# A weight stream of a decoder layer, issued by one engine or by two in turn

## The chip, the cores and the metric

The kernel runs on the 8 cores of one Trainium2 chip. Each core handles one of the 8 batch rows and reads its own copy of all weights; the cores exchange nothing. The metric is the device time in microseconds of the slowest core. Before the change it was 134.91 us (median of 3 runs, 134.66 to 135.16).

## The reference, cut to what matters

One layer of a decoder on x (8 x 128 x 512): a first mixing step, a cross attention over a second sequence, and a feed-forward step, each behind a layer norm and added to x.

```python
def _L0_attn_ref(x, w1, w2, b2, sparse_mask):
    attn = jnp.einsum('ds,td->st', w1, w2) * sparse_mask
    y = jnp.einsum('bds,st->bdt', x, attn) + b2
    return jax.nn.gelu(y, approximate=False)

def _L0_xattn_ref(hidden_states, key_value_states, attention_mask, position_bias, ln_weight, w_q, w_k, w_v, w_out):
    x = _rmsnorm(hidden_states, ln_weight)                 # 128 x 512
    h_q = (x @ w_q.T).reshape(b, lq, H, DH)                # H = 32 heads of DH = 128
    h_k = (key_value_states @ w_k.T).reshape(b, lk, H, DH)
    h_v = (key_value_states @ w_v.T).reshape(b, lk, H, DH)
    score = jnp.einsum('bqhd,bkhd->bhqk', h_q, h_k) + position_bias[None]
    ...                                                    # mask, softmax, mask
    attn = jnp.einsum('bhqk,bkhd->bqhd', score, h_v).reshape(b, lq, H * DH)
    return hidden_states + attn @ w_out.T

x = x + _L0_attn_ref(_layernorm(x), ...)
x = x + _L0_xattn_ref(_layernorm(x), ctx_4096, mask_BxSxS2_bk0, ...)
x = x + _L0_ffn_ref(_layernorm(x), ...)                    # weight, bias and low-rank adapters
```

The four matrices w_q, w_k, w_v and w_out of the cross attention have 4096 x 512 values each, 8 MB in float32, 32 MB together. They are most of what a core reads.

## The kernel before

The four large matrices are cut into 32 chunks of 1 MB, each four heads of one matrix (kinds k, q, v, o; chunk k3 holds heads 12 to 15 of w_k). `stream_order` (L40) lists them in the order in which TensorE uses them: k0, k1, q0, k2, q1, v0, k3, q2, v1, o0, k4, and so on to q7 (number 26), v6 (27), o5 (28), v7 (29), o6 (30), o7 (31). The chunks pass through a ring of 12 slots in SBUF (`weights`; RING = 12); chunk n lies in slot n % 12. Each slot has a semaphore that says that its chunk has landed, and one semaphore for all, `chunk_used`, counts the chunks that TensorE is done with.

SyncE issues every large transfer, one behind the other on one DMA queue (L223 to L252): the weights of the mixing step (w_sb) with x between them, the mask sp_mask, the small ctx_tail, ffn_w, chunk 0, bias_tail, and chunks 1 to 31. From chunk 12 on it first waits until the chunk that held the slot is used (L238). The last two chunks, o6 and o7, come in quarters of 256 KB with semaphores of their own (L245). ScalarE issues only eight small transfers at the start, on its own queue (L333 to L340).

The mask of this input leaves only the last 32 keys to look at, so the attention runs by the plan `fast`: 8 units of four heads, one chunk of each kind per unit. For unit u TensorE projects the keys (L684), multiplies the query weights by the turned keys (L719, the q chunk), turns the result (L574), and forms the scores (L780). VectorE and ScalarE make the softmax (L529 to L540 and L385). The scores are turned (L760), and the values (L684, the v chunk) times w_out (L719, the o chunk) are added up in PSUM (L735). The v and o work of a unit comes two units after its k and q work. The program order on TensorE is fixed by the loop from L750 on; nothing is chosen at run time but the branch between the plans `fast` and `full`.

The last section (L797 to L836) takes o6 and o7 in quarters, adds them up, and goes over to the feed-forward step (L647, L656), the final norm, and two stores of the result (L251).

Of the kernel before, what the change touches and what calls it, by code (L numbers as in the profile page):

```python
# [32 lines left out]
RING = 12  # L33
# [6 lines left out]
def stream_order(chunks):  # L40


    order = [("k", 0)]
    for n in range(chunks + 2):
        order += [(kind, m) for kind, m in (("k", n + 1), ("q", n), ("v", n - 1), ("o", n - 2)) if 0 <= m < chunks]
    return order


def build(nc, x, keep_mask, w12, sparse_mask, b2, chunks, ctx_tail, ctx_all, bias_tail, bias_all, ln_weight,
# [8 lines left out]
    ORDER = stream_order(CHUNKS)  # L58
# [6 lines left out]
    with ExitStack() as ctx:  # L65
        def sb(name, shape, dt=F32):
            return ctx.enter_context(nc.sbuf_tensor(name, shape, dt))

        def sem(name):
            return ctx.enter_context(nc.semaphore(name))  # L70


        weights = sb("weights", [P, RING, CHUNK])
# [74 lines left out]
        weights_in = [sem(f"weights_in{i}") for i in range(RING)]  # L148
# [19 lines left out]
        chunk_used = sem("chunk_used")  # L168
# [18 lines left out]
        def cols(c):  # L187
            return slice(c * P, (c + 1) * P)

        def half_of(i):  # L190
            return slice(i * (D // 2), (i + 1) * (D // 2))
# [8 lines left out]
        def place(kind, n):  # L200
            return ORDER.index((kind, n))

        def f32(ap):
            return ap.bitcast(F32)

        def new_chunk(plan, u):

            return u // plan.per_chunk if 0 <= u < plan.units and u % plan.per_chunk == 0 else None
# [14 lines left out]
        @block.sync  # L223
        def _(sp):
            def load_w12(c):
                sp.dma_start(w12_sb[:, c].rearrange("p m t -> p (m t)"), w12[c]).then_inc(w12_in[c], 16)

            load_w12(0)
            sp.dma_start(x_rows[:], x).then_inc(x_in, 16)
            for c in range(1, DC):  # L230
                load_w12(c)
            sp.dma_start(sp_mask[:], sparse_mask.rearrange("(c p) t -> p c t", p=P)).then_inc(sp_in, 16)
            sp.dma_start(ctx_tail_sb[:].rearrange("p c k -> p (c k)"), ctx_tail).then_inc(ctx_in, 16)
            sp.dma_start(ffn_w[:].rearrange("p c t -> p (c t)"), ffn_weight).then_inc(ffn_w_in, 16)
            for n in range(len(ORDER)):
                if n >= RING:

                    sp.wait_ge(chunk_used, n - RING + 1)  # L238
                if n < len(ORDER) - 2:
                    sp.dma_start(weights[:, n % RING, :], chunks[n]).then_inc(weights_in[n % RING], 16)  # L240
                else:

                    for c in range(DC):
                        quarter = slice(c * D, (c + 1) * D)
                        sp.dma_start(weights[:, n % RING, quarter],  # L245
                                     chunks[n][:, quarter]).then_inc(last_in[n - len(ORDER)][c], 16)
                if n == 0:
                    sp.dma_start(bias_of[fast], bias_tail).then_inc(bias_in, 16)
            for i in range(2):
                sp.wait_ge(result_done, i + 1)  # L250
                sp.dma_start(out[:, half_of(i)], result[:, half_of(i)]).then_inc(out_stored, 16)  # L251
            sp.wait_ge(out_stored, 32)  # L252
# [79 lines left out]
        def _(act):  # L332
# [11 lines left out]
            act.activation(norm_rows[:], x_rows[:], ACT.Identity, bias=shift_x, scale=rstd_x).then_inc(x_normed, 1)  # L344
            act.wait_ge(x_turn_done, 1)
            act.copy(x_turned[:].rearrange("p c t -> p (c t)"), turn_ps[:]).then_inc(x_turn_copied, 1)
            act.wait_ge(spread_done, 1)
            act.copy(ffn_bias_rows[:], spread_ps[:]).then_inc(spread_copied, 1)
            act.wait_ge(y_done, 1)
# [15 lines left out]
            def attention(plan):  # L365
                if plan is full:
                    act.dma_start(ctx_all_sb[:].rearrange("p c k -> p (c k)"), ctx_all).then_inc(full_ctx_in, 16)
                    act.dma_start(bias_of[full], bias_all).then_inc(full_bias_in, 16)
                width = plan.per_chunk * P

                for u in range(plan.units + plan.lag - 1):
                    v = u - plan.lag
                    n = new_chunk(plan, v)
                    if n is not None:
                        act.wait_ge(v_turn_done, n + 1)
                        act.copy(v_turned[:, n % 2, 0:plan.per_chunk, :].rearrange("p j t -> p (j t)"),
                                 v_ps[:, 0:width]).then_inc(v_turn_copied, 1)
                    if 0 <= u - 1 < plan.units:
                        act.wait_ge(prob_turn_done, u)
                        act.copy(prob_turned[:, (u - 1) % plan.prob_slots, :], prob_turn_ps[:, 0:P]).then_inc(prob_turn_copied, 1)  # L380
                    if u < plan.units:
                        act.wait_ge(g_turn_done, u + 1)
                        act.copy(g_turned[:], g_turn_ps[:]).then_inc(g_turn_copied, 1)  # L383
                        act.wait_ge(s_shifted, u + 1)
                        act.activation(score[:], score[:], ACT.Exp).then_inc(exp_done, 1)  # L385
                    n = new_chunk(plan, v + 1)
                    if n is not None:
                        act.wait_ge(v_done, n + 1)
                        act.copy(v_rows[:, 0:width], v_ps[:, 0:width]).then_inc(v_copied, 1)
                    if 0 <= v < plan.units - 2:  # L390
                        act.wait_ge(vo_done, v + 1)
                        act.copy(vo_rows[:], vo_ps[:]).then_inc(vo_copied, 1)  # L392


                n = new_chunk(plan, plan.units - 1)
                for w in range(2):
                    for c in (0, 2):
                        act.wait_ge(last_vo_done, DC * w + c + 1)
                        act.copy(vo_rows[:, cols(c)], last_vo_ps[c][:, cols(c)]).then_inc(last_vo_copied[c], 1)
                        if n is not None and (w, c) == (0, 0):  # L400
                            act.wait_ge(v_turn_done, n + 1)
                            act.copy(v_turned[:, n % 2, 0:plan.per_chunk, :].rearrange("p j t -> p (j t)"),
                                     v_ps[:, 0:width]).then_inc(v_turn_copied, 1)

            general = branch(act)
            with act.If(general):
                attention(full)
            with act.Else():
                attention(fast)
# [503 lines left out]
```

## Time and profile before

The rows are read from the slowest core, number 3.

| what | value |
|---|---|
| median of 3 runs | 134.91 us |
| the profiled execution | 134.29 us |
| its span on core 3 | 132.5 us |
| spans of the 8 cores | 130.6 to 132.5 us |
| TensorE busy (matmul) | 101.9 us, 77% |
| VectorE, ScalarE, GpSimd busy | 41.8, 27.9, 13.8 us |
| SyncE's DMA queue (q1) | 38.87 MB, 88.9% of 16 engines' span |
| ScalarE's DMA queue (q10) | 0.22 MB, 0.8% |

The span runs from the first to the last instruction of the program on that core; the device time of the same execution is 1.8 us longer. Matmuls and weight loads overlap, and the ends of matmuls are modelled. A wait is put down to what ended last before the instruction could start. Times of rows are from the start of the span.

### The profile page before, as it was taken

The numbers are of one execution on the slowest core, as the hardware profiler recorded it, in microseconds if no ns is written. First come the engines' busy times: TensorE is split into PE (matmuls) and PEld (weight loads), VectorE is DVE, ScalarE is ACT, GpSimd is POOL, SyncE is SP. The second block draws the span as 40 slices with busy tenths as digits, with TensorE's granted clock in tenths as the row PEclk, the third lists the DMA queues.
The fourth block names the chain that finished last, engine by engine and source line by source line (L and its number), as shares of the span: only waits on it lengthen the run. The fifth ranks groups of instructions, "written<-read, shape, count | busy, mean of one in ns | idle before, by whom it ended". The sixth has DMA issues, their size and how long they took to land.

```text
span 132.5 us, 2347 instructions; the slowest of 8 cores (130.6 to 132.5 us)
## 1 busy us (share of the span) xinstructions
PE 101.9 (77%) x978; PEld 61.0 (46%) x978; DVE 41.8 (32%) x119; ACT 27.9 (21%) x69; POOL 13.8 (10%) x30
## 2 busy tenths in 40 slices
PE   0599999999405776969698998886349968778991
PEld 0244543443204414828274947655123927354590
DVE  0400345066940102345353232525002132501152
ACT  0320101052460001021322132321100132132320
POOL 3030000006686000000000000000000000000050
PEclk9999999999995555599999999999975799999998
DMA  3986999999999999999999999999999999999202
GB/s 105 281 251 191 305 320 304 341 349 329 331 326 366 326 356 344 336 339 336 341 336 344 317 341 331 341 329 319 346 324 344 336 341 339 283 254 292 81 0 79
DMA packets 8162, 39.28 MB, mean 296 GB/s; under 512 B 1394, under 2 KB 1778, under 8 KB 4180
## 3 DMA queue, kind: packets, MB, share of 16 engines
q1 hardware_dynamic: 7440, 38.87, 88.9%
q10 hardware_dynamic: 708, 0.22, 0.8%
q8 instruction: 9, 0.15, 0.4%
q14 instruction: 5, 0.04, 0.1%
HBM read 38.82 MB, written 0.26 MB: 295 GB/s over the span
## 4 chain that ended last, share of the span: by engine, by line
PE 47%; DMA 38%; issue 7%; DVE 4%; ACT 1%; DVEq 0%
DMA weights<-chunk 35%; PE bank L581 12%; PE bank L684 8%; PE bank L719 6%; PE bank L574 4%; PE bank L780 3%; DMA w_sb<-w 3%; PE bank L600 3%; PE bank L611 3%; PE bank L606 3%; DVE g_rows L512 2%; PE bank L735 2%; ACT g_turned L383 1%; PE bank L595 1%; PE bank L656 1%
## 5 line engine op out<-in xcount | busy, mean ns | idle before, releaser
L684 PE MATMUL bank<-weights,ctx_tail_sb 128*32 128x128 f32 x512 | 20.2, 302 | 10.1 <-issue 7.7
L684 PEld LDWEIGHTS bank<-weights,ctx_tail_sb 128*32 128x32 f32 x512 | 15.4, 120 | 15.1 <-issue 13.3
L581 PE MATMUL bank<-w_sb 128*128 128x512 f32 x32 | 16.2, 666 | 4.7 <-DMA w_sb<-w 4.7
L719 PE MATMUL bank<-weights,k_turned 128*32 128x512 f32 x64 | 10.8, 732 | 3.1 <-DMA weights<-chunk 3.1
L581 PEld LDWEIGHTS bank<-w_sb 128*128 128x128 f32 x32 | 6.7, 216 | 12.6 <-issue 7.9
L719 PE MATMUL bank<-weights,v_turned 128*32 128x128 f32 (+1 forms) x112 | 9.7, 417 | 3.4 <-DMA weights<-chunk 3.3
L780 PE MATMUL bank<-g_turned,q_turned 128*128 128x128 f32 x64 | 9.8, 302 | 2.1 <-ACT g_turned L383 2.1
L735 PE MATMUL bank<-prob_turned,vo_rows 128*128 128x128 f32 x64 | 11.0, 304 | 0.3 <-ACT vo_rows L392 0.3
L324 POOL TENSOR_TENSOR x_lo<-x_turned,x_hi 128x256 fp32r<-128x256 f32 x2 | 1.5, 736 | 85.0 <-ACT x_hi L416 85.0
L780 PEld LDWEIGHTS bank<-g_turned,q_turned 128*128 128x128 f32 x64 | 8.7, 211 | 3.0 <-ACT g_turned L383 1.8
L735 PEld LDWEIGHTS bank<-prob_turned,vo_rows 128*128 128x128 f32 x64 | 9.1, 209 | 1.8 <-issue 1.2
L529 DVE TENSOR_TENSOR score<-bank,bias_tail_sb 128x128 f32<-128x128 f32 x8 | 2.3, 292 | 22.9 <-PE bank L780 22.9
L512 DVE COPY g_rows<-bank 128x512 f32<-128x512 f32 x8 | 5.5, 691 | 11.8 <-PE bank L719 11.8
L574 PE MATMUL bank<-ident,g_rows 128*128 128x128 f32 x32 | 6.2, 323 | 3.5 <-DVE g_rows L512 3.5
L383 ACT COPY g_turned<-bank 128x512 f32<-128x512 f32 x8 | 4.7, 586 | 19.3 <-PE bank L574 19.3
L496 DVE COPY k_rows<-bank 128x128 f32<-128x128 f32 x8 | 2.3, 290 | 15.0 <-PE bank L684 15.0
L385 ACT ACTIVATE score<-score 128x128 f32<-128x128 f32 x8 | 2.5, 310 | 20.4 <-DVE score L533 20.4
L574 PEld LDWEIGHTS bank<-ident,g_rows 128*128 128x128 f32 x32 | 3.9, 160 | 5.5 <-DVE g_rows L512 5.5
L574 PEld LDWEIGHTS bank<-ident,k_rows 128*128 128x128 f32 x8 | 1.2, 155 | 8.6 <-DVE k_rows L496 4.4
L317 POOL TENSOR_TENSOR ffn_w_lo<-ffn_w,ffn_w_hi 128x512 fp32r<-128x512 f32 x4 | 4.9, 1267 | 1.6 <-ACT ffn_w_hi L363 1.6
L719 PEld LDWEIGHTS bank<-weights,v_turned 128*32 128x32 f32 x112 | 2.6, 108 | 5.2 <-issue 4.2
L266 POOL TENSOR_TENSOR numbers<-numbers 128x1 f32<-128x1 f32 x4 | 2.2, 556 | 26.7 <-DVE numbers L431 26.3
(103 smaller groups left out, 105.8 us busy)
## 6 DMA issues: line engine op xcount, KB each, us to landing
weights<-chunk SPq DMA_DIRECT2D x30, 1024.0 KB, 24.7
w_sb<-w SPq DMA_DIRECT2D x4, 512.0 KB, 7.3
weights<-chunk SPq DMA_DIRECT2D x8, 256.0 KB, 23.5
sp_mask<-sparse_mask SPq DMA_DIRECT2D x1, 1024.0 KB, 14.2
ffn_w<-ffn_weight SPq DMA_DIRECT2D x1, 1024.0 KB, 16.8
bias_tail_sb<-bias_tail SPq DMA_DIRECT2D x1, 512.0 KB, 20.6
x_rows<-x SPq DMA_DIRECT2D x1, 256.0 KB, 4.2
out<-gelu_rows SPq DMA_DIRECT2D x2, 128.0 KB, 1.8
```

Source lines behind the costliest of these rows:

```text
L317: pool.tensor_tensor(ffn_w_lo[:, c, :], ffn_w[:, c, :], f32(ffn_w_hi[:, c, :]), ALU.subtract).then_inc(ffn_w_lo_done, 1)
L383: act.copy(g_turned[:], g_turn_ps[:]).then_inc(g_turn_copied, 1)
L512: dve.tensor_copy(g_rows[:], g_ps[:]).then_inc(g_copied, 1)
L574: t = pe.transpose(dst[:, cols(c)], src[:, cols(c)], ident[:])
L581: mm = pe.matmul(mix_ps[c][:], w12_sb[:, d, 0, cols(c)], w12_sb[:, d, 1, :], start=d == 0, stop=d == DC - 1)
L600: mm = pe.matmul(y_ps[:], x_turned[:, c, :], mix[:, c, :], start=False, stop=c == DC - 1)
L606: pe.matmul(lora_ps[c][:], lora_a_sb[0:RANKS, cols(c)], lora_b_sb[0:RANKS, :], start=True, stop=True).then_inc(lora_done, 1)
L611: mm = pe.matmul(center_ps[:], mean_of[:], ffn_w[:, c, :], start=c == 0, stop=c == DC - 1)
L684: mm = pe.matmul(dst[group_rows(j), 0:P], ctx_of[:, c, :], w[:, c, j, :], start=c == 0, stop=c == DC - 1)
L719: mm = pe.matmul(dst[group_rows(j), at], rows[:, group_rows(j)], w[:, j, of_axis, :], start=True, stop=True)
L735: return pe.matmul(x2_turn_ps[c // 2][:, cols(c % 2)], vo_rows[:, cols(c)], prob_turned[:, v % plan.prob_slots, :], start=False, stop=v == ...
L780: mm = pe.matmul(s_ps[:, 0:P], q_turned[:, c, :], g_turned[:, cols(c)], start=c == 0, stop=c == DC - 1)
```

## The change

Chunks with an odd number below 30 (k1, k2, v0 and so on to v7; 15 of the 32) are issued by ScalarE on its own queue. SyncE skips them and issues the others, and everything else as before. ScalarE issues the first six odd chunks (1 to 11) right behind its copy of the turned x, and the other nine behind the exponential of a unit: chunk 13 at unit 0, 15 at unit 1, 17 and 19 at unit 2, 21 and 23 at unit 3, 25 and 27 at unit 4, 29 at unit 5. Ahead of each it waits for the slot as SyncE did. Chunks, sizes, slots, semaphores and the work of the other engines stay.

```diff
+        def on_act(n):
+
+            return n % 2 == 1 and n < len(ORDER) - 2
+
...
             for n in range(len(ORDER)):
+                if on_act(n):
+                    continue
                 if n >= RING:
 
                     sp.wait_ge(chunk_used, n - RING + 1)
...
             act.copy(x_turned[:].rearrange("p c t -> p (c t)"), turn_ps[:]).then_inc(x_turn_copied, 1)
+            for n in range(RING):
+                if on_act(n):
+                    act.dma_start(weights[:, n, :], chunks[n]).then_inc(weights_in[n], 16)
             act.wait_ge(spread_done, 1)
...
+                def load_behind_queries(m):
+
+                    since = place("q", m - 1) + RING + 1 if m else RING
+                    for n in range(since, min(place("q", m) + RING + 1, len(ORDER))):
+                        if on_act(n):
+                            act.wait_ge(chunk_used, n - RING + 1)
+                            act.dma_start(weights[:, n % RING, :], chunks[n]).then_inc(weights_in[n % RING], 16)
...
                         act.activation(score[:], score[:], ACT.Exp).then_inc(exp_done, 1)
+                        if (u + 1) % plan.per_chunk == 0:
+                            load_behind_queries(u // plan.per_chunk)
```

SyncE's queue before, from the mask to the stores (chunk is a weight chunk, ffn_w the feed-forward weight, bias_tail the position bias):

```order
L232 DMA sp_mask<-sparse_mask 128x4x512
L233 DMA ctx_tail_sb<-ctx_tail 128x128
L234 DMA ffn_w<-ffn_weight 128x2048
L240 DMA weights<-chunk 128x2048
L248 DMA bias_tail_sb<-bias_tail 128x1024
L240 DMA weights<-chunk 128x2048 x29
L245 DMA weights<-chunk 128x512 x8
L251 DMA out<-gelu_rows 128x256 x2
```

The same place now:

```order
L236 DMA sp_mask<-sparse_mask 128x4x512
L237 DMA ctx_tail_sb<-ctx_tail 128x128
L238 DMA ffn_w<-ffn_weight 128x2048
L246 DMA weights<-chunk 128x2048
L254 DMA bias_tail_sb<-bias_tail 128x1024
L246 DMA weights<-chunk 128x2048 x14
L251 DMA weights<-chunk 128x512 x8
L257 DMA out<-gelu_rows 128x256 x2
```

SyncE keeps the transfers ahead of the chunks, 15 whole chunks and the eight quarters; 15 whole chunks are gone from its queue.

ScalarE now, at the start (x_turned is the copy of the turned x, gelu_rows the end of the mixing step):

```order
L350 ACTIVATE norm_rows<-x_rows,numbers 128x512
L352 COPY x_turned<-bank 128x512
L355 DMA weights<-chunk 128x2048 x6
L357 COPY ffn_bias_rows<-bank 128x512
L359 ACTIVATE gelu_rows<-bank 128x512
```

The six transfers stand between two copies that stood side by side before. And ScalarE now in the attention, units 1 and 2 of the plan `fast` (score is the exponential, v_rows and vo_rows are copies of the value work):

```order
L400 COPY g_turned<-bank 128x512
L402 ACTIVATE score<-score 128x128
L386 DMA weights<-chunk 128x2048
L408 COPY v_rows<-bank 128x128
L393 COPY v_turned<-bank 128x128
L397 COPY prob_turned<-bank 128x128
L400 COPY g_turned<-bank 128x512
L402 ACTIVATE score<-score 128x128
L386 DMA weights<-chunk 128x2048 x2
L408 COPY v_rows<-bank 128x128
L411 COPY vo_rows<-bank 128x512
```

One or two transfers stand behind the exponential of each of the units 0 to 5, ahead of the copies of the value work.

## Rows read from the trace of the kernel before

**Rows 1.** Page, part 2: DMA engines' busy tenths and GB/s, 40 slices.
```profile
DMA  3986999999999999999999999999999999999202
GB/s 105 281 251 191 305 320 304 341 349 329 331 326 366 326 356 344 336 339 336 341 336 344 317 341 331 341 329 319 346 324 344 336 341 339 283 254 292 81 0 79
```

**Rows 2.** Chain that ended last, in order of time: start us, us, what.
```profile
74.70 24.07 DMA weights<-chunk
...
99.92 22.85 DMA weights<-chunk
```

**Rows 3.** Waits: engine line waited for: us in total, times, longest.
```profile
PE bank L719 <- DMA weights<-chunk: 6.5, 7, 1.8
...
PE bank L684 <- DMA weights<-chunk: 2.1, 1, 2.1
```

**Rows 4.** DMA queues from 2.4 to 14.7 us: packets, MB, share of 16 engines.
```profile
q1 hardware_dynamic: 955, 2.78, 76.2%
q10 hardware_dynamic: 708, 0.22, 8.8%
```

**Rows 5.** Timeline of SyncE, single issues: start us, us, engine, line, transfer.
```profile
3.07 0.68 SPq L232 DMA_DIRECT2D sp_mask<-sparse_mask  x1
...
79.35 0.33 SPq L240 DMA_DIRECT2D weights<-chunk  x1
...
84.55 0.33 SPq L240 DMA_DIRECT2D weights<-chunk  x1
...
84.92 0.79 SPq L240 DMA_DIRECT2D weights<-chunk  x1
```

**Rows 6.** DMA issues, the same four in turn: KB, us from issue to landing.
```profile
sp_mask<-sparse_mask SPq DMA_DIRECT2D x1, 1024.0 KB, 14.2
...
weights<-chunk SPq DMA_DIRECT2D x1, 1024.0 KB, 29.0
...
weights<-chunk SPq DMA_DIRECT2D x1, 1024.0 KB, 30.0
...
weights<-chunk SPq DMA_DIRECT2D x1, 1024.0 KB, 32.4
```

**Rows 7.** Timeline of ScalarE: start us, us, engine, line, instruction, idle before.
```profile
14.49 0.59 ACT L346 COPY x_turned<-bank 128x512 f32<-128x512 f32 x1 [6.17 <-PE bank L574]
22.41 0.59 ACT L348 COPY ffn_bias_rows<-bank 128x512 f32<-128x512 f32 x1 [7.33 <-PE bank L595]
...
55.50 0.31 ACT L385 ACTIVATE score<-score 128x128 f32<-128x128 f32 x1 [3.27 <-DVE score L533]
```

**Rows 8.** Tile weights: duration of an issue, ns min/median/max, first and last.
```profile
L240 SPq DMA_DIRECT2D weights<-chunk x30: 327/384/7562, 5.0 to 84.9; - x30
```

**Rows 9.** Timeline of TensorE, work on chunks 18, 22, 26, 28 and 30.
```profile
84.36 1.06 PE L684 MATMUL bank<-weights,ctx_tail_sb 128*32 128x128 f32 x32
...
95.79 1.08 PE L684 MATMUL bank<-weights,ctx_tail_sb 128*32 128x128 f32 x32 [2.07 <-DMA weights<-chunk]
...
108.51 1.06 PE L719 MATMUL bank<-weights,k_turned 128*32 128x512 f32 x8 [1.00 <-DMA weights<-chunk]
...
114.72 1.07 PE L719 MATMUL bank<-weights,v_turned 128*32 128x512 f32 x8 [0.83 <-DMA weights<-chunk]
...
119.74 0.97 PE L719 MATMUL bank<-weights,v_turned 128*32 128x128 f32 x16 [1.08 <-DMA weights<-chunk]
```

**Rows 10.** Stretches: PE, PEld, DVE, ACT, POOL busy (instructions), PEclk, DMA share, GB/s.
```profile
34.60:41.00 6.40, 0.08 (x4) 0.11 (x8) 3.33 (x5) 3.55 (x8) 4.79 (x5) 0.88 0.99 340
41.00:57.00 16.00, 12.75 (x126) 7.99 (x126) 3.65 (x12) 0.90 (x2) 0.81 (x1) 0.51 1.00 341
57.00:85.00 28.00, 24.75 (x383) 17.29 (x383) 11.08 (x35) 7.60 (x22) 0.00 (x0) 1.00 1.00 337
85.00:98.00 13.00, 8.02 (x120) 4.95 (x112) 3.16 (x10) 2.65 (x8) 0.00 (x0) 0.98 0.99 333
98.00:104.50 6.50, 5.40 (x24) 3.37 (x25) 0.89 (x2) 0.85 (x2) 0.00 (x0) 0.51 1.00 334
```

## Prediction

> **What bounds the kernel now.** I read the 40 slices first. From about 14 us to 120 us the DMA engines are busy in every slice, at some 340 GB/s [rows 1]: the stream never pauses. The chain of waits agrees: its two long pieces, 24.07 and 22.85 us, are transfers of weight chunks, the second one ending with the first quarter of the last chunk [rows 2]. Yet TensorE waits for chunks only 6.5 us in seven waits and 2.1 us in one [rows 3], and the timeline puts these late: chunk 18 is taken at 84.36 without a wait, then chunk 22 waits 2.07, chunk 26 1.00, chunk 28 0.83 and chunk 30 1.08 us [rows 9]. So up to 85 us chunks land ahead of their use, and from there each is taken nearly as it lands. The time is therefore set by two things: when the last bytes land, and in which order the last chunks land. The change can leave the first alone and still move the second.
>
> **What the change leaves.** The bytes are the same, and the engines that move them are busy 0.99 to 1.00 of the time [rows 10]. I cost the rate at no change; bounds: nothing in these rows shows two large streams side by side, the lowest slice in mid-stream has 317 GB/s and the highest 366, against 337 in the stretch from 57 to 85 us [rows 1, 10], so the stream could run 6% slower to 9% faster. I take 0, since the busy share leaves no idle time to fill. The Trainium skill ("DMA: Bandwidth & Descriptors", Issuing engines are not separate DMA queues) says the same: transfers started by several engines run on the same 16 DMA engines, and only the sequencer's time to start them is saved. By that rule alone the change would be worth nothing; it is a rival below.
>
> **ScalarE's issues.** An issue takes 0.33 to 0.38 us as a rule; the 7.56 us is one that was held up [rows 8]. Six stand behind the copy that ends at 14.49 + 0.59 = 15.08, and ScalarE's next work is at 22.41 [rows 7]: 6 x 0.38 = 2.3 us is hidden in 7.33 us of waiting. With one held up for 7.56 it would be 9.5 us, 2.1 beyond the wait; that too would be taken up by the stream's lead before 85 us. The other nine cost 0.33 us each, once or twice per unit, behind an exponential, so the softmax doesn't wait; the copies of the value work do, by 0.3 to 0.8 us, and what they feed is used a unit later. I take 0; were all nine on the path, 3.0 us. The slot that each issue waits for is free by then: each number was chosen one ring behind the unit's query chunk, which is used before the exponential. SyncE's own waits for slots lose the odd chunks, which releases nothing, as the queue is full anyway.
>
> **The order of landing.** This is the term that counts. From about 17 us there are two queues with work. How do the DMA engines share? Early on both queues were busy: from 2.4 to 14.7 us the engines took 955 packets of SyncE's queue and 708 of ScalarE's [rows 4], near one to one although one queue's packets were tiny. The Trainium skill ("DMA: Bandwidth & Descriptors", Queues, rings and completion order) states that each DMA engine goes round robin between the queues that have work, packet by packet; the counts agree. Chunks on both queues have packets of one size, so each queue gets half the bytes.
>
> Now the two queues are not equally long. When sp_mask has landed, at 3.07 + 14.2 = 17.3 us [rows 5, 6], SyncE's queue still has ctx_tail, ffn_w and bias_tail (1.56 MB) beside chunk 0, then 2, 4, 6. ScalarE's has only chunks 1, 3, 5. From there to the landing of chunk 29 at 84.92 + 32.4 = 117.3 us [rows 5, 6] the engines move 31.56 MB in 100 us, 3.17 us per MB. At half rate a queue lands a chunk every 6.34 us, so
> - odd chunk 2k+1 lands at 17.3 + 6.34 (k + 1): chunk 11 at 55.3, chunk 29 (k = 14) at 112.4;
> - even chunk 2k lands at 17.3 + 6.34 (k + 2.56): chunk 0 at 33.5, chunk 18 at 90.6, chunk 22 at 103.3.
>
> ScalarE's queue hardly runs dry: chunk 13 is issued behind the exponential at 55.50 [rows 7], just as 11 lands, and later ones are issued well ahead. So odd chunks run ahead and lie unused in their slots, and the even ones come late. Chunk 18 is wanted at 84.36 [rows 9] and lands 6.2 us after; chunk 22, wanted at 95.79 - 2.07 + 6.2 = 99.9, lands 3.4 us after. These waits alone don't set the end. Chunk 26, the last query chunk, does: a softmax and the whole last section hang on it. The odd queue is done before it, so when chunk 26 has landed, just chunks 28, 30 and 31 are missing. Before, that amount was missing when chunk 28 had landed, at 84.55 + 30.0 = 114.55 us [rows 5, 6]. Chunk 26 had landed at 79.35 + 29.0 = 108.35 [rows 5, 6]. With the same rate it comes 6.2 us later; this needs no share of the queues, only that chunk 29 is in by then.
>
> **The sum.** Behind chunk 26 the work stays the same from 108.51 to the end of the span, 24.0 us, in which 0.83 + 1.08 = 1.91 us are waits for chunks 28 and 30 [rows 9]. These chunks now land 2.8 us and up behind chunk 26, while their use comes 5.4 and 9.3 us behind it without the waits, so they are no longer late: 6.2 - 1.9 = +4.3 us. If the softmax takes the place of those waits, +6.2.
>
> To that comes the clock. After TensorE had stood idle for 6.4 us its granted clock was 0.51 for 16 us, the lower of its two levels, 1.2 GHz, and after 13 us in which it was busy 8.02 us (62%) it was 0.51 for 6.5 us with 5.40 us of work [rows 10]. Now the waits ahead of chunks 22 and 26 make a stretch like the second one end where chunk 26 begins. Such a drop there would cost 5.40 / 2 = 2.7 us; without one 0. I take half, 1.3, as I can't place it.
>
> 134.29 (the profiled execution) + 4.3 + 1.3 = 139.9 us. That execution is 0.6 us below the median of the runs, so I forecast **140.5 us** for the median. Its own range: 139.2 (no drop) to 134.9 + 6.2 + 2.7 = 143.8.
>
> **The rivals.**
> - *Faster: two queues raise the rate.* For it: single packets wait on memory, and the rate wanders between 317 and 366 GB/s [rows 1]. Against: the busy share is full already. At 366 instead of 337 chunk 26 lands at 17.3 + 97.2 / 1.086 = 106.8, 1.5 us earlier than before, and the waits of 1.9 behind it go: 134.9 - 3.4 = 131.5. It decides from the point where chunk 26 is in by 108.35 + 1.9 = 110.3, a rate 4.6% up. Chance 0.12.
> - *No change: the shares come out so that chunks land about in order* (SyncE's queue gets some 53 of 100, which makes up for its 1.56 MB), or nothing but the time of issue changes. Chunk 26 then lands by about 110.3, its 1.9 us taken up by the waits behind it: 134.9, between 134 and 136. That is also what the rule on issuing engines of the Trainium skill, named above, would make of it. For it: 955 to 708 packets is 57 to 43 [rows 4]. Against: in that stretch ScalarE's queue was fed late and with pieces. Chance 0.13.
> - *Slower the other way: ScalarE's queue is starved.* With 40 of 100 or less, or with issues that come late because the exponentials do, chunk 29 is last. It is used just before chunk 30, which without its wait is taken at 118.7 [rows 9]; landing only at 99.92 + 22.85 = 122.8 with the last chunk [rows 2], it makes 4.1 and about 1 for its own work, with 1.3 for the clock: 141.3. For it: nine issues now hang on the softmax. Against: they are early by some 10 us, as chunk 13 shows least. Chance 0.08.
> - The forecast: 0.67.
>
> **Range and chances.** Low end 135.0: it takes in most of the second rival and leaves out the first (0.12 and a little). High end 144.0 takes in the forecast's own top and the third rival. A measurement of this kernel can tell about 0.5%, 0.7 us, from no change. Faster: the first rival and a little of the second, 0.14. Same: 0.09, most of the rest of the second. Slower: 0.77.
>
> **What would show it.** In the profile of the changed kernel: two DMA queues with about 23 MB and 16 MB; GB/s in mid-stream near 337; TensorE's waits for weights up from 8.6 us to 15 us and more, the first large one at chunk 18 (k6) near 85 to 90 us; chunk 29 landing before chunk 26; chunk 26 landing at 113 to 115.5 us; no wait at chunks 30 and 31. If ScalarE's six issues last beyond 22.4 us, the start is late too. A mid-stream rate above 350 GB/s, or chunk 26 landing before 111 us, would make the forecast wrong.

## The result

In the first comparison the changed kernel took 136.73 us (median of 20 runs) against 134.94 us before (20 runs). The ratio of the runs is 1.0086, with a 95% interval of 1.0055 to 1.0116: slower by 1.2 us, where +5.6 us was forecast. Two further sets (kernels run together, with runs of the kernel before among them) gave other sizes. In one the ratio was 1.0302 (1.0243 to 1.036), or +4.1 us. In the other set only two runs of the changed kernel can be compared, 135.20 and 136.72 us against a median of 134.36 us before: +0.8 and +2.4 us, too few for an interval. So the sign is sure and the size wanders from 0.9 to 3%. Some executions are longer while some cores show a lower granted clock: the ratios leave them out, and where a trace has such cores only the others are read (4 to 7 in the first comparison, e4 and e10, and 2 to 7 in k0 and e5). The profile after is that of the second set.

The page of its slowest core, number 1 (span 139.7 us): the slices, then the queues with packets, MB and their share of 16 engines.

```profile
PEclk9999999999975555899999999959995995599999
DMA  3997999999999999999999999999999999970002
GB/s 86 216 248 245 277 315 310 340 347 328 324 340 324 338 347 317 359 331 328 331 336 328 314 340 317 324 347 340 326 312 343 357 321 243 314 234 25 0 0 75
...
q1 hardware_dynamic: 5280, 23.14, 52.4%
q10 hardware_dynamic: 2868, 15.95, 34.0%
```

The stream is as dense as before [rows 1] and split in 23 and 16 MB. TensorE's waits for weights on this core (line 703 is the k and v work, 738 the q and o work; total us, times, longest):

```profile
PE bank L703 <- DMA weights<-chunk: 9.5, 4, 4.2
...
PE bank L738 <- DMA weights<-chunk: 3.1, 1, 3.1
```

They add up to 12.6 us where 8.6 stood [rows 3], and they stand in other places. The timeline of TensorE (start, us, line, work, and the wait ahead of it) at chunks 18, 22, 26, 28 and 30:

```profile
90.78 1.42 PE L703 MATMUL bank<-weights,ctx_tail_sb 128*32 128x128 f32 x32 [3.85 <-DMA weights<-chunk]
...
103.86 1.08 PE L703 MATMUL bank<-weights,ctx_tail_sb 128*32 128x128 f32 x32 [4.17 <-DMA weights<-chunk]
...
115.90 1.94 PE L738 MATMUL bank<-weights,k_turned 128*32 128x512 f32 x8 [3.12 <-DMA weights<-chunk]
...
123.55 1.04 PE L738 MATMUL bank<-weights,v_turned 128*32 128x512 f32 x8
...
127.31 0.62 PE L738 MATMUL bank<-weights,v_turned 128*32 128x128 f32 x16
```

These answer to [rows 9]: chunk 18 is taken at 90.78 instead of 84.36, chunk 26 at 115.90 instead of 108.51 us, and the waits at chunks 28 and 30 are gone. This core looks as forecast. Others don't. The same execution on core 2, the fastest (span 132.1 us), at chunks 22, 26 and 29:

```profile
96.21 1.08 PE L703 MATMUL bank<-weights,ctx_tail_sb 128*32 128x128 f32 x32 [1.67 <-DMA weights<-chunk]
...
108.64 1.07 PE L738 MATMUL bank<-weights,k_turned 128*32 128x512 f32 x8 [0.85 <-DMA weights<-chunk]
...
118.63 1.08 PE L703 MATMUL bank<-weights,ctx_tail_sb 128*32 128x128 f32 x32 [0.63 <-DMA weights<-chunk]
```

Here chunk 26 comes as early as before, and chunk 29 (the last row) is the late one. Over the eight cores chunk 26 is taken between 108.6 and 116.7 us, and the span follows it: 132.1 us on core 2, 139.3 and 139.7 on the two that take it last.

### The profile page after: what moved, and what is told of

Its sections match the earlier page's. It is cut to its first block, busy times and chain, and to the rows that moved or that the text cites. A ratio compares the mean times of both kernels' runs of the same rounds, so it can differ in the third digit from the quotient of the medians.

```text
span 136.3 us, 2347 instructions; the slowest of 8 cores (131.2 to 136.3 us)
## 1 busy us (share of the span) xinstructions
PE 104.9 (77%) x978; PEld 61.5 (45%) x978; DVE 41.8 (31%) x119; ACT 27.8 (20%) x69; POOL 13.8 (10%) x30
## 4 chain that ended last, share of the span: by engine, by line
PE 55%; DMA 28%; DVE 7%; issue 5%; ACT 2%; DVEq 0%
DMA weights<-chunk 25%; PE bank L600 12%; PE bank L738 8%; PE bank L703 7%; PE bank L754 5%; PE bank L593 5%; PE bank L630 4%; PE bank L799 4%; PE bank L619 3%; PE bank L625 3%; DMA w_sb<-w 3%; DVE g_rows L531 3%; ACT g_turned L400 1%; PE bank L614 1%; PE bank L615 1%
## 5 line engine op out<-in xcount | busy, mean ns | idle before, releaser
L703 PE MATMUL bank<-weights,ctx_tail_sb 128*32 128x128 f32 x512 | 19.1, 293 | 11.0 <-DMA weights<-chunk 7.3
L703 PEld LDWEIGHTS bank<-weights,ctx_tail_sb 128*32 128x32 f32 x512 | 14.8, 117 | 15.9 <-issue 14.1
L738 PE MATMUL bank<-weights,k_turned 128*32 128x512 f32 x64 | 11.5, 787 | 3.9 <-DMA weights<-chunk 3.9
L799 PE MATMUL bank<-g_turned,q_turned 128*128 128x128 f32 x64 | 9.0, 285 | 2.1 <-ACT g_turned L400 2.1
L799 PEld LDWEIGHTS bank<-g_turned,q_turned 128*128 128x128 f32 x64 | 8.0, 197 | 2.8 <-ACT g_turned L400 1.8
L593 PE MATMUL bank<-ident,k_rows 128*128 128x128 f32 x8 | 2.9, 366 | 3.7 <-DVE k_rows L515 3.7
L630 PE MATMUL bank<-ffn_w,mean_of 128*128 128x512 f32 x8 | 5.5, 852 | 0.0
```

Of the source, the lines that this page charges most:

```text
L593: t = pe.transpose(dst[:, cols(c)], src[:, cols(c)], ident[:])
L630: mm = pe.matmul(center_ps[:], mean_of[:], ffn_w[:, c, :], start=c == 0, stop=c == DC - 1)
L703: mm = pe.matmul(dst[group_rows(j), 0:P], ctx_of[:, c, :], w[:, c, j, :], start=c == 0, stop=c == DC - 1)
L738: mm = pe.matmul(dst[group_rows(j), at], rows[:, group_rows(j)], w[:, j, of_axis, :], start=True, stop=True)
L799: mm = pe.matmul(s_ps[:, 0:P], q_turned[:, c, :], g_turned[:, cols(c)], start=c == 0, stop=c == DC - 1)
```

## The experiments

Four theories were to be told apart. A: the loss is the order of landing, and chunk 26 is late because SyncE's queue is longer. B: two streams cost time at the start, before 45 us, and the rest only follows. C: issues that come late starve ScalarE's queue, and that is the loss. D: two large queues cost time as such, in whatever order. The table gathers what came out. "26 taken" is TensorE's start on chunk 26 over the cores that are read, from each trace; the last column has its mean and the mean span. Kernels are compared within a set.

| set | kernel | ScalarE issues | ratio to before (95%) | 26 taken, us | mean: taken, span |
|---|---|---|---|---|---|
| 1 | before | none | | 107.1 to 109.8 | 108.4, 131.5 |
| 1 | changed (cores 4 to 7) | odd, 1 to 29 | 1.0086 (1.0055 to 1.0116) | 108.5 to 112.7 | 110.3, 132.9 |
| 2 | changed (r1) | odd, 1 to 29 | 1.0302 (1.0243 to 1.036) | 108.6 to 116.7 | 113.4, 136.4 |
| 2 | e1 | the same, issued earlier | 1.0419 (1.0353 to 1.0486) | 114.2 to 116.7 | 115.5, 138.2 |
| 2 | e2 | as e1, and 1.5 MB more | 1.0441 (1.0376 to 1.0506) | 111.9 to 119.0 | 115.7, 137.0 |
| 2 | e3 | odd, 1 to 11 | 1.0019 (0.9983 to 1.0056) | 107.0 to 111.7 | 109.3, 132.8 |
| 3 | before (k0, cores 2 to 7) | none | | 108.0 to 110.7 | 109.3, 132.9 |
| 3 | e4 (cores 4 to 7) | odd, 13 to 29 | 1.034 (1.026 to 1.0421) | 112.9 to 114.8 | 113.6, 137.0 |
| 3 | e5 (cores 2 to 7) | as e1, and 0.75 MB more | 1.0354 (1.029 to 1.0419) | 114.0 to 116.6 | 115.0, 136.4 |
| 3 | e6 | odd, 1 to 29, the first six 8 us later | 1.0154 (1.0094 to 1.0214) | 112.6 to 114.6 | 113.7, 135.5 |
| 4 | changed (r2) | odd, 1 to 29 | no interval | 107.5 to 111.6 | 109.5, 132.1 |
| 4 | e7 | as e1, from 17 to 18 us on | 1.0359 (1.0287 to 1.043) | 109.3 to 112.9 | 111.8, 135.0 |
| 4 | e8 | none, small transfers later | 1.0021 (0.9982 to 1.0059) | 107.2 to 111.3 | 108.4, 131.5 |
| 5 | e9 | odd, 1 to 19 | 1.0051 (1.0018 to 1.0083) | 106.2 to 109.3 | 107.2, 131.2 |
| 5 | e10 (cores 4 to 7) | half of each chunk, 0 to 29 | 1.0897 (1.082 to 1.0975) | 117.2 to 118.5 | 118.0, 140.1 |
| 6 | e11 | none, order shifted | 1.0422 (1.0374 to 1.0469) | 113.9 to 117.2 | 116.1, 138.8 |
| 6 | e12 | none, pairs swapped | 1.0242 (1.0186 to 1.0297) | 112.0 to 114.7 | 113.2, 135.9 |

**The changed kernel again, and the one before.** r1 and r2 are the changed kernel unaltered, k0 the one before.

> The changed kernel once more, for a profile beside others of the same chip. Theory A (order of landing): the loss comes from the chunks that land late on one queue, and which queue is late is settled on each core near 55 to 60 us, where ScalarE's queue is empty from the landing of chunk 11 until chunk 13 gets going: cores where that gap is short have chunk 26 late (111 us and later), cores where it is long have the odd chunks late (chunk 27 after 113.5 us). Ratio to before 1.005 to 1.013. Theory B (start): the part before 45 us got longer under two streams and the rest only follows; then first use of chunk 0 is later than before by about as much as the end, and chunk 26 no later than 109 us.

> The changed kernel a third time, since its loss was 0.9 percent in the first result and 3.0 percent in the second. Theory A (order of landing, set by offsets of a few us at the start and near 57 us): the loss lies between 0.5 and 3.5 percent, and the profile's cores with chunk 26 at 112 us and later are the long ones.

> The kernel before once more, for its profile on the chip of this call: chunks in order, chunk 26 at 107 to 111 us, last quarter near 124 us.

Measured: r1 as shown above, with a ratio beyond the expected 1.005 to 1.013; r2 with chunk 26 at 111.61 us on its slowest core (span 134.9). Of k0 core 5 (span 133.5), the stretch from 60 to 110 us (busy times of PE, PEld, DVE, ACT, POOL; PEclk, DMA share, GB/s), with chunk 26 taken at 110.73 us:

```profile
60.00:110.00 50.00, 37.73 (x556) 25.38 (x556) 15.95 (x51) 11.97 (x34) 0.00 (x0) 1.00 1.00 334
```

What chunk 26 is worth is best read within r1's set, beside e3, which is as fast as the kernel before. In the mean of the eight cores r1 takes chunk 26 4.1 us later than e3 and ends 3.6 us later: the place of the loss is chunk 26, and behind it half a us comes back. On e3's slowest core (span 134.0 us) chunk 26 comes at

```profile
111.66 1.07 PE L738 MATMUL bank<-weights,k_turned 128*32 128x512 f32 x8 [1.01 <-DMA weights<-chunk]
```

**Issues as early as the slots allow (e1).** The nine later issues move forward: 13 ahead of unit 0, 15 and 17 one unit earlier, and the other six from behind the exponential to ahead of it.

```diff
+                if plan is fast:
+                    load(13)
...
+                        if plan is fast:
+                            for n in {2: (19,), 3: (21, 23), 4: (25, 27), 5: (29,)}.get(u, ()):
+                                load(n)
...
+                        if plan is fast and u <= 1:
+                            load((15, 17)[u])
```

> The changed kernel with ScalarE's later nine issues moved forward, to where their slots come free: chunk 13 ahead of unit 0 (about 47 us instead of 55 to 60), 15 and 17 one unit earlier, 19 to 29 behind the copy of the turned g, some 3 us earlier. No engine gets more work. Theory A: ScalarE's queue no longer runs empty, both queues keep half the rate, the even chunks fall behind on every core as forecast: chunk 26 at 112.5 to 115 us, time 137.5 to 140 us, slower than the changed kernel though every transfer is issued earlier. Theory B (start): no difference to the changed kernel, 136 to 136.5 us. Rival C (late issues starve ScalarE's queue and that is the whole loss): back to before, 134.9 us.

Measured: slower than the change itself, 1.0419. Chunk 13 lands at 64 to 66 us instead of 68 to 70, and chunk 26 is late on all eight cores: taken 6.2 us later than in e3 in the mean, with a span 5.4 us longer. The slowest (span 140.6 us):

```profile
92.21 1.67 PE L714 MATMUL bank<-weights,ctx_tail_sb 128*32 128x128 f32 x32 [4.52 <-DMA weights<-chunk]
...
105.37 1.20 PE L714 MATMUL bank<-weights,ctx_tail_sb 128*32 128x128 f32 x32 [4.04 <-DMA weights<-chunk]
...
116.60 1.94 PE L749 MATMUL bank<-weights,k_turned 128*32 128x512 f32 x8 [2.30 <-DMA weights<-chunk]
```

The better ScalarE's queue is fed, the worse: theory C falls. What e1 takes away is the gap that the change has between chunks 11 and 13. In r1 it looks like this (ScalarE's issues on core 2, and the packets of the queues from 55.9 to 59.9 us and from 59.9 to 62.9 us):

```profile
14.38 2.78 ACTq L355 DMA_DIRECT2D weights<-chunk  x6
55.90 0.34 ACTq L386 DMA_DIRECT2D weights<-chunk  x1
```

```profile
q1 hardware_dynamic: 181, 1.34, 99.2%
q10 hardware_dynamic: 1, 0.01, 1.2%
...
q10 hardware_dynamic: 63, 0.52, 56.1%
q1 hardware_dynamic: 66, 0.44, 41.2%
```

Chunk 11 had landed at 55.3, chunk 13 is issued at 55.90, and its packets flow only from about 60: for some 4.5 us SyncE's queue has the engines alone. By an estimate from the forecast's rate (1 MB in 3.17 us, so half of it is 0.158 MB per us) that gives it 4.5 x 0.158 = 0.7 MB more and takes as much from the other, 1.4 MB between them, nearly the 1.56 MB that it was behind.

**Part of the chunks (e3, e4, e9).** Only the condition changes: `n < RING` in e3, `RING <= n < len(ORDER) - 2` in e4, `n < 20` in e9.

```diff
-            return n % 2 == 1 and n < len(ORDER) - 2
+            return n % 2 == 1 and n < RING
```

> Only the first six odd chunks (1 to 11) are issued by ScalarE; 13 to 29 go back to SyncE. Two streams run from 17 to about 56 us, one queue after that. Theory A: order from chunk 12 on as in the kernel before, so chunk 26 at 107 to 109.5 us and time 134.5 to 135.4 us. Theory B (start): the start is that of the changed kernel, so 136 us or more.

> Only the later nine odd chunks (13 to 29) are issued by ScalarE, behind the exponentials; 1 to 11 stay with SyncE. SyncE's queue then has chunks 10 to 12 or so ahead of it when ScalarE's starts. Theory A (order of landing, half the rate each): chunk 13 at about 64 to 68 us, ahead of chunk 12 at 66 to 71, the even ones behind from there, chunk 26 at 111 to 115 us, time 1.5 to 4.5 percent above before. Theory B (the loss starts with the two streams before 45 us): the start is that of the kernel before, so no loss, within 0.5 percent.

> The changed kernel with ScalarE issuing only the odd chunks below 20 (1 to 19); 21 to 29 go back to SyncE. Two streams run from 20 to about 87 us, one from there. Theory A (order of landing, paid only where TensorE takes chunks as they land): the queues level out by about 90 us, chunk 26 lands at 107 to 110.5 us, ratio 0.996 to 1.007. Theory D (two large streams cost by themselves): two thirds of the loss of its neighbours remains, 1.01 to 1.025.

Measured: the first six cost nothing, the later nine cost 3.4%, and two queues up to chunk 19 cost 0.5%. Theory B falls: e3 has the start of the changed kernel and no loss, e4 the start of the kernel before and nearly the whole loss. e9's slowest core (span 132.5 us) from 60 to 110 us, and its chunk 26:

```profile
60.00:110.00 50.00, 39.78 (x567) 26.87 (x565) 15.95 (x51) 12.19 (x34) 0.00 (x0) 0.97 1.00 334
```

```profile
109.28 1.06 PE L738 MATMUL bank<-weights,k_turned 128*32 128x512 f32 x8 [1.90 <-DMA weights<-chunk]
```

Two streams side by side until chunk 19 has landed, at 87 to 91 us, hardly harm, since up to 85 us chunks land ahead of their use [rows 9]; in the last 30 us they do.

**Level queues (e2, e5, e6, e7).** If SyncE's longer queue were all, making the two equal should bring the time back. e2 gives ScalarE ffn_w and bias_tail ahead of chunk 1, e5 a quarter of ffn_w and bias_tail; e6 issues the first six later, e7 makes ScalarE wait for the context, until 17 or 18 us. e2, e5 and e7 stand on e1.

```diff
-            sp.dma_start(ffn_w[:].rearrange("p c t -> p (c t)"), ffn_weight).then_inc(ffn_w_in, 16)
...
-                if n == 0:
-                    sp.dma_start(bias_of[fast], bias_tail).then_inc(bias_in, 16)
...
+            act.dma_start(ffn_w[:].rearrange("p c t -> p (c t)"), ffn_weight).then_inc(ffn_w_in, 16)
+            act.dma_start(bias_of[fast], bias_tail).then_inc(bias_in, 16)
             for n in range(RING):
```

That was e2; in e5 the first line added to ScalarE is

```diff
+            act.dma_start(ffn_w[:, 3], ffn_weight[:, 3 * D:]).then_inc(ffn_w_in, 16)
```

and e7 has none of these, but

```diff
+            act.wait_ge(ctx_in, 16)
             for n in range(RING):
```

In e6 the loop over the first six stands behind the copy of the ffn bias rows instead of ahead of it.

> As e1, and the 1 MB of ffn_w and the 0.5 MB of bias_tail are issued by ScalarE ahead of chunk 1 instead of by SyncE, so that the two queues are equally long from the start. Theory A: chunks land in pairs in about the order of use, chunk 26 at 108 to 110.5 us and chunk 27 within 2 us of it, time 134.2 to 135.6 us, the kernel before within 0.5 percent. Theory B (start): 136 us or more, as two streams run early just as in the changed kernel. Theory D (two queues lower the rate): 136 us or more, with the last quarter landing 1 us or more later than before.

> As e1 (ScalarE's issues as early as the slots allow), with the 1.56 MB ahead of the even chunks shared out: ScalarE issues a quarter of ffn_w (0.25 MB) and bias_tail (0.5 MB) ahead of chunk 1, SyncE the rest. In e2 all 1.5 MB had gone over, which only turned the handicap round. Theory A: pairs land together, chunks 26 and 27 within 3 us of each other and 26 before 111 us, ratio to before 0.995 to 1.012, against 1.042 and 1.044 in e1 and e2. Theory D (two large queues are slow by themselves, in whatever order): ratio 1.03 or more, as in e1 and e2.

> The changed kernel with one block moved: ScalarE's first six issues stand behind its copy of the ffn bias rows, at about 23 us instead of 15 us. SyncE's queue is alone for some 8 us longer and moves about 1.3 MB more by then. The issues of 13 to 29 stay behind the exponentials. Theory A: most of the 1.56 MB of handicap is gone, chunk 26 at 106 to 110.5 us; the loss falls from 3 percent to 1 percent or less, unless the odd chunks become the late ones (chunk 27 beyond 114 us). Theory D: 1.03 as before. If issuing later helps, the start of the stream on ScalarE was too early, not too late.

> As e1 (ScalarE's queue never runs empty), with one wait more: ScalarE's first six issues wait until ctx_tail has landed, about 18 us instead of 15 us. Issued at 15 us (e1) the even chunks are some 8 us late, issued at 23 us (e6) the odd ones some 10 us; 3 us later than e1 should put the two queues about level. Theory A: chunks land in pairs near the order of use, 1 at 28 to 31, 10 and 11 within 4 us of each other, chunk 26 at 109 to 112 us and 27 at 110 to 114 us, ratio to before 1.00 to 1.02, well below e1's 1.042. Theory D (two large queues cost by themselves, in whatever order): 1.03 to 1.045 again.

Measured: e2 and e5 miss. They turn the lag round: ScalarE's chunks are now the late ones (chunk 27 lands at 115 to 121 us in both), TensorE is held up by those ahead of chunk 26, and the loss stays. The stretch that I had left out shows in e6: ScalarE issues from 24.83 us, and on its slowest core the queues took, from 24.8 to 28.8 us and from 28.8 to 31.8 us:

```profile
q1 hardware_dynamic: 231, 1.39, 100.5%
q10 hardware_dynamic: 1, 0.01, 0.5%
...
q1 hardware_dynamic: 74, 0.52, 50.7%
q10 hardware_dynamic: 64, 0.52, 50.1%
```

A queue that comes in beside a long one moves its first bytes 4 us after the issue. With that, e6's odd chunks are late: TensorE waits 2.44 us for chunk 23, the q chunk of the unit before the last, and 26 is held up behind it although it has landed by 109.3 us on every core. The loss, 1.5%, is half of r1's: a start 8 us later changes which queue is late, and the size of the loss with it.

e7 gets them nearly level (chunks 26 and 27 land within 2.6 us of each other on each core) and still loses 3.6%, where theory A expected 1.00 to 1.02 and D 1.03 to 1.045. Its slowest core (span 136.6 us), from 60 to 110 and from 112 to 119 us, and chunk 26:

```profile
60.00:110.00 50.00, 38.90 (x557) 25.81 (x556) 15.92 (x51) 12.26 (x34) 0.00 (x0) 0.97 0.99 337
112.00:119.00 7.00, 5.74 (x26) 3.81 (x27) 0.69 (x1) 0.85 (x2) 0.00 (x0) 0.52 1.00 283
```

```profile
112.87 1.94 PE L750 MATMUL bank<-weights,k_turned 128*32 128x512 f32 x8 [3.46 <-DMA weights<-chunk]
```

The rate is that of before, 337 GB/s [rows 10]. e8 below has one queue for all chunks and belongs to the same set: over the eight cores both have 336 GB/s from 60 to 110 us (the row shows e8's core 7), and the last quarter of o7 lands at 123.3 us in e7 and 123.4 in e8. So D's number came without D's cause. What differs is the order: chunk 26 is taken 3.4 us later than in e8, about one chunk time, and the span is 3.5 us longer. Level queues land a pair together, so the earlier of the two is late by about one chunk. Behind chunk 26 the granted clock falls to 0.52, on cores 3 and 7 (0.51 and 0.54) as well.

```profile
60.00:110.00 50.00, 41.08 (x572) 27.90 (x571) 17.36 (x54) 12.60 (x36) 0.00 (x0) 0.97 1.00 336
```

**The order alone (e11, e12).** The kernel before, one queue, with SyncE's loop in another order: in e11 the odd chunks run ahead as they land in e1; in e12 neighbours are swapped.

```diff
-            for n in range(len(ORDER)):
+            for n in (0, 1, 3, 2, 5, 7, 4, 9, 6, 11, 8, 13, 10, 15, 12, 17, 14, 19, 16, 21, 18, 23, 20, 25, 22, 27, 24, 29, 26, 28, 30, 31):
```

```diff
-            for n in range(len(ORDER)):
+            for n in (0, 1, 3, 2, 5, 4, 7, 6, 9, 8, 11, 10, 13, 12, 15, 14, 17, 16, 19, 18, 21, 20, 23, 22, 25, 24, 27, 26, 29, 28, 30, 31):
```

> The kernel before, one queue on SyncE for all chunks, but issued in about the order in which they landed in e1: 0, 1, 3, 2, 5, 7, 4, 9, 6, 11, 8, 13, 10 and so on to 27, 24, 29, 26, 28, 30, 31. ScalarE issues no chunk. Theory A (order): chunk 26 lands where 28 did, 113.5 to 117 us, and the loss of e1 is there without a second queue: ratio 1.025 to 1.05. Theory D (two large streams cost by themselves): with one stream no loss beyond 0.5 percent.

> As e11, with the smallest change of order: from chunk 2 on each pair is swapped (3, 2, 5, 4, to 29, 28), which puts each even chunk where level queues (e7) put it, one chunk time late. Theory A: chunk 26 at 110.5 to 113.5 us, ratio 1.012 to 1.036, at most e7's loss of 3.6 percent. Theory D: within 0.5 percent.

Measured: 1.0422 and 1.0242, with ScalarE issuing no chunk. e11's core 7 (span 139.6 us), from 60 to 110 us and at chunks 18, 22 and 26:

```profile
60.00:110.00 50.00, 37.92 (x510) 24.31 (x508) 14.24 (x45) 10.26 (x29) 0.00 (x0) 0.90 1.00 335
```

```profile
92.43 1.94 PE L684 MATMUL bank<-weights,ctx_tail_sb 128*32 128x128 f32 x32 [4.63 <-DMA weights<-chunk]
104.37 1.08 PE L684 MATMUL bank<-weights,ctx_tail_sb 128*32 128x128 f32 x32 [2.53 <-DMA weights<-chunk]
...
117.08 1.82 PE L719 MATMUL bank<-weights,k_turned 128*32 128x512 f32 x8 [3.57 <-DMA weights<-chunk]
```

The full rate, waits like e1's at the same chunks, and e1's loss: the order of landing is enough, and a second queue isn't needed for it. Both ratios are within what theory A expected, and D expected no loss. Theory A stands; D falls for whole chunks. One caution: on e11's cores 1 and 6 the stretch has 322 and 320 GB/s, so part of its slowest core's time is rate; core 7 shows the loss without that.

**The start, and halves (e8, e10).** e8 is the kernel before with ScalarE's last four small transfers moved behind the normalized x, from 2.5 to 8.5 us, to see whether they hold up the stream's start. e10 sends each whole chunk as two halves of 512 KB, one per queue, so that both halves of a chunk should land together.

```diff
-            act.dma_start(starts_i, lora_starts.partition_broadcast(P)).then_inc(lora_in, 16)
-            act.dma_start(batch_i, batch_index.partition_broadcast(P)).then_inc(lora_in, 16)
...
+            act.dma_start(starts_i, lora_starts.partition_broadcast(P)).then_inc(lora_in, 16)
+            act.dma_start(batch_i, batch_index.partition_broadcast(P)).then_inc(lora_in, 16)
...
```

```diff
-                    sp.dma_start(weights[:, n % RING, :], chunks[n]).then_inc(weights_in[n % RING], 16)
+                    sp.dma_start(weights[:, n % RING, 0:2 * D], chunks[n][:, 0:2 * D]).then_inc(weights_in[n % RING], 16)
...
+            act.wait_ge(ctx_in, 16)
+            for n in range(RING):
+                act.dma_start(weights[:, n, 2 * D:], chunks[n][:, 2 * D:]).then_inc(weights_in[n], 16)
...
-                    pe.wait_ge(weights_in[at % RING], 16 * (at // RING + 1))
+                    pe.wait_ge(weights_in[at % RING], 32 * (at // RING + 1))
```

> The kernel before, one queue for all chunks, with four of ScalarE's eight small loads (the adapters and their two index rows, 196 KB in about 500 packets) moved from 2.5 us to behind the normalized x, about 8.5 us. If the end is set by when the bytes land, what is lost early is lost for good: SyncE's queue had 244 GB/s from 2.4 to 14.7 us, where the small packets ran, and 337 GB/s later. If the small packets cost that rate wherever they run, no change (within 0.5 percent). If they cost it only beside the 4 KB rows of the first weights, up to 1.5 us faster.

> Both queues, half the bytes on each, but in order: every whole chunk is split in two halves of 512 KB, the first issued by SyncE and the second by ScalarE; the start on ScalarE (18 us) and the early issues are those of e7. A chunk now needs no longer to land than on one queue, and chunk n is always ahead of chunk n + 1. Theory A (order): chunk 26 complete at 107.5 to 110.5 us, ratio 0.996 to 1.012. Theory D (two large streams cost by themselves): 1.03 or more, as in e7 with 1.036.

Measured: e8 1.0021 (0.9982 to 1.0059), no change. (The 244 GB/s in its expectation are both queues together [rows 4].) e10 1.0897 (1.082 to 1.0975), far from theory A's 0.996 to 1.012. Its rate from 60 to 110 us is 328 to 329 GB/s on the cores 4 to 7, where e9's eight cores have 334 in the mean: about 2% less, too little for 9%. The trace shows the rest. A transfer raises its chunk's semaphore by 16 in single steps, and each step has its time. Half of chunk 26's 32 steps are in by 106.5 to 108.6 us on these cores, about when theory A had the whole chunk, but the last comes at 117.1 to 118.4 us, and TensorE waits for it. From the first step to the last it takes 14.2 to 16.7 us here, and 1.6 to 4.8 us in e9. So most of each chunk is in time and a part trails by some 10 us. Why it trails is open: neither the shorter rows nor the two queues are shown to be the cause.

## Why the prediction was right in direction and wrong in size

- **What bounds the kernel.** Right: what sets the end is the landing order around chunk 26, not the bytes. Within each set the kernels that take chunk 26 late are the slow ones, and the mean span follows the mean time at which it is taken (r1 and e1 beside e3, e7 beside e8).
- **The rate, 0.** Right to about half a us. From 60 to 110 us, mean of eight cores: 334.1 GB/s before, 334.8 in r2, 336 in e7. In r1 it was 331.8 where e3 of the same set had 335.0, 1% or 0.5 us; as e11 has 328.4 on one queue, two queues don't explain it. The last quarter of o7 landed 1.3 us later in r1 than in e3 (125.9 against 124.6 us, means), and r1's slowest core didn't wait for it. The rule of the Trainium skill ("DMA: Bandwidth & Descriptors", Issuing engines are not separate DMA queues), that transfers of several issuing engines run on the same DMA engines, agrees on the rate; the time doesn't follow it to "no change", as e1 and e11 show, since the issuing engine also decides the order.
- **ScalarE's issues, 0.** Right: the first six take 4.14 us on r1's core 1 and its wait at the next copy stays 7.3 us [rows 7].
- **Half to each queue.** Right while both have work, as a round robin by packets, which the Trainium skill states ("DMA: Bandwidth & Descriptors", Queues, rings and completion order), would give. From 60 to 63 us on r1's core 1 (packets, MB, share):

```profile
q10 hardware_dynamic: 59, 0.48, 47.0%
q1 hardware_dynamic: 63, 0.47, 45.7%
```

- **The order of landing, +6.2 us for chunk 26: the step that failed.** It took both queues to be level at 17.3 us with 1.56 MB more on SyncE's, and said that "ScalarE's queue hardly runs dry", so that chunk 26 would land at 113 to 115.5 us on every core. The queue does run dry. Its first packets come some 4 us after its first issue, which is at 14 to 17 us in r1, and once chunk 11 has landed it moves nothing for 1.5 us on r1's core 1 and 4.6 us on core 2. In both gaps SyncE's queue makes up ground. I had checked that chunk 13 is issued just as chunk 11 lands, and not how long an issue takes to move data. In the first comparison, the one that was forecast, the 6.2 us came out as 1.2 in the profiled execution: chunk 26 lands at 109.5 us in the mean of the cores 4 to 7, where it landed at 108.4 on the same cores before. In r2 it is nothing (108.0 us against 108.3 in e8), and in r1 4.1 us (113.3 against 109.2 in e3). Most cores of r2 and one of r1 thus meet the forecast's own sign of being wrong, chunk 26 before 111 us. The length of the gap goes with the size: r1's cores 5 and 1, with 0.7 and 1.5 us, get chunk 26 last (116.5 and 115.8 us), core 2, with 4.6 us, gets it first (108.5), and in r2 the gap is 3.4 to 5.3 us on all cores. With the gap filled, as in e1, the step holds: all eight cores are at 114 us and above, 6.2 us behind e3 in the mean, and the loss is 4.2%, about the 4.1% of the forecast.
- **That a chunk lands at one moment** was taken for granted, and it doesn't. On r1's core 5 half of chunk 26's 16 steps are in by 107.8 us, and the last comes at 116.5. In the mean of eight cores, half are in 1.8 us later than in e3 and the last 4.1 us later, so more than half of what r1 loses there is in parts that trail. In e1 the two are 6.0 and 6.2 us: there the whole chunk is late, as forecast.
- **Chunk 29 ahead of chunk 26.** Wrong for the same reason: on r1's core 1 it lands at 119.4 us, 3.6 behind chunk 26. It wasn't waited for there.
- **The waits behind chunk 26, -1.9, and the clock, +1.3.** About right. From chunk 26 to the end of the span it was 24.0 us [rows 9], or 23.1 in the mean of the eight cores; on r1's core 1 it is 139.7 - 115.9 = 23.8 (mean 23.0), without waits and with the drop that I couldn't place:

```profile
115.00:122.00 7.00, 5.70 (x25) 3.77 (x26) 0.69 (x1) 0.85 (x2) 0.00 (x0) 0.52 0.94 276
```

  The granted clock is at the lower of its two levels, 1.2 GHz, as in [rows 10], after the waits at chunks 22 and 26. On e1's cores 2 and 6, where the granted clock is 1.00 from 116 to 122 us, the same piece takes 21.3 us, so the drop is worth about 2.5, near the full price of 2.7.
- **The rivals.** "No change" came nearest in the first set, with 134.9 us, and chunk 26 was in by its 110.3 us on three of the cores 4 to 7. But not by its cause: the shares were half and half, and the gap brought the queues level. Where they are level throughout, in e7, the loss is 3.6%: that rival's price was wrong too, as a level pair still brings the needed chunk one chunk time late.

What stays open is what sets the gap, and with it why the first set lost 0.9% and the second 3.0% with the same program. In r1 chunk 13 is issued 0.4 to 3.0 us before the last step of chunk 11 on seven of eight cores, in r2 0.1 to 1.4 us after it on seven of eight, which fits the smaller loss there; why r1 issues earlier wasn't separated. The kernel before runs at 134.4 to 134.9 us in some sets and at 136.6 to 137.1 us in others, and r1 is from one of the slower sets. The gap alone doesn't give each core's landing either, as the trailing parts show, and why parts of a chunk trail isn't known.

## What to carry to other kernels

A stream that one queue delivers in the order of use loses that order when it is split over two, even where the bytes per us stay the same: each chunk then travels at half speed, and which of them comes late depends on a few us of offset between the queues. Before such a split, look from which time on chunks are taken as they land; ahead of that point it cost nothing or 0.5% here (e3, e9), behind it 1 to 4%. To price a reordering apart from the queues, reorder the single queue (e11).

## What the runs showed of the hardware that I had not expected

- A transfer issued on a queue that was empty, beside a long busy one, moved its first bytes some 4 us after the issue (1 packet in the first 4.0 us on r1's core 2 and in e6; 3.4 to 4.3 us to the first packet at the start on r1's eight cores). SyncE's first transfer, with nothing beside it, took 1.0 to 1.3 us in r1.
- The parts of one 1 MB transfer land apart: from the first to the last of chunk 26's 16 steps it takes 3.4 to 6.7 us on the eight cores before, and 5.0 to 11.4 us in r1. In e10, with halves on two queues, it takes 14.2 to 16.7 us on the cores that are read.
- The size of the loss isn't a property of the program alone: spans of one execution run from 132.1 to 139.7 us over the cores of r1, against 131.1 to 134.0 in e3 of the same set.
